# A fused decoder layer: self-attention with products of its weights, and per-head query and key normalisation on ScalarE

## What was changed

The weights of the self-attention are multiplied with each other once, ahead of the first tile: (Wq Wk^T) takes the place of Wq and Wk, and (Wv Wo), halved, takes the place of Wv and Wo. A tile then has one 512-wide projection, whose first half is transposed and multiplied with the transposed normed input (kept whole in a new tile) for the scores, and whose second half is multiplied with the probabilities and is already the output. The division by the sum of the softmax moves into the residual addition. In the cross-attention the squares of queries and keys are made a head at a time on ScalarE with their sum as a second result, and the scaling of the queries is made a head at a time on ScalarE, in four quarters. Some buffers are placed in another order, so the loads of the expert weights that go over them, and the load of `wq`, wait for other signals.

```diff
-        qkv_w = [sb(f"qkv_w{n}", [P, C, 3 * D], F32R) for n in (HI, LO)]
-        x_g, x_n, v = (sb(name, [P, D]) for name in ("x_g", "x_n", "v"))
+        qkv_w = [sb(f"qkv_w{n}", [P, C, 2 * D], F32R) for n in (HI, LO)]
+        x_g, x_n = (sb(name, [P, D]) for name in ("x_g", "x_n"))
         qk = sb("qk", [P, 2 * D])
+        v = qk[:, D:2 * D]
...
                 sp.wait_ge(sig["qk_projected"], TILES)
-                sp.wait_ge(sig["v_projected"], TILES)
-                sp.wait_ge(sig["q_projected"], 4 * TILES)
+                sp.wait_ge(sig["self_proj"], TILES)
+                sp.wait_ge(sig["q_biased"], 4 * TILES)
...
             def load_most_gate_up():
-                sp.wait_ge(sig["q_transposed"], 2 * TILES)
-                sp.wait_ge(sig["k_transposed"], TILES)
+                sp.wait_ge(sig["scored"], 2 * TILES)
...
             def ahead(i):
                 if i == 1:
+                    sp.wait_ge(sig["fused_made"], 1)
                     sp.dma_start(q_work[:, :].rearrange("p (c n) -> p c n", c=C), split3(wq))\
...
-            def square_keys(t):
-                pool.wait_ge(sig["k_biased"], t + 1)
-                nc.gpsimd.tensor_tensor(k2s[:, :, :], k2[:, :, :], k2[:, :, :], ALU.mult).then_inc(sig["k_squared"], 1)
-
-            def scale_queries(t):
-                pool.wait_ge(sig["q_rstd"], 2 * t + 2)
-                nc.gpsimd.tensor_tensor(q2s[:, half:, :], q2[:, half:, :],
-                                        q2_rs[:, half:].unsqueeze(2).to_broadcast([P, half, HD]),
-                                        ALU.mult).then_inc(sig["q_normed_b"], 1)
...
-                at(d, scale_queries)
                 at(a, power_x)
...
-                at(c, square_keys)
                 at(c, power_queries, 1)
...
-                product(bank_a[:, 1, :], xnt, lambda b, c: qkv_w[b][:, c, 0:2 * D]).then_inc(sig["qk_projected"], 1)
-                product(bank_a[:, 0, 0:D], xnt, lambda b, c: qkv_w[b][:, c, 2 * D:3 * D])\
-                    .then_inc(sig["v_projected"], 1)
+                product(bank_a[:, 1, :], xnt, lambda b, c: qkv_w[b][:, c, :]).then_inc(sig["qk_projected"], 1)
...
-                pe.wait_ge(sig["v_copied"], t + 1)
-                for c in range(2 * C):
+                for c in range(C):
...
-                    last = nc.tensor.matmul(bank_a[:, 1, 0:P], qkt[:, c, :], qkt[:, C + c, :], start=(c == 0),
+                    last = nc.tensor.matmul(bank_a[:, 1, 0:P], tt[:, c, :], xnf[:, c, :], start=(c == 0),
...
-                pe.wait_ge(sig["self_probs"], t + 1)
+                pe.wait_ge(sig["self_exp"], t + 1)
                 pe.wait_ge(sig["x1_lo"], t)
-                nc.tensor.transpose(bank_b[:, 0, 0:P], p1n[:, :], identity[:, :]).then_inc(sig["self_pt"], 1)
+                nc.tensor.transpose(bank_b[:, 0, 0:P], p1[:, :], identity[:, :]).then_inc(sig["self_pt"], 1)
 
             def self_attend(t):
                 pe.wait_ge(sig["self_pt_copied"], t + 1)
-                for c in range(C):
-                    last = nc.tensor.matmul(bank_b[:, 0, c * P:(c + 1) * P], v[:, c * P:(c + 1) * P], p1t[:, :],
-                                            start=True, stop=True)
-                last.then_inc(sig["self_out"], 1)
-
-            def self_output(t):
-                if isinstance(t, int) and t == 0:
-                    pe.wait_ge(sig["small_loaded"], 16 * SMALL)
-                pe.wait_ge(sig["self_ot"], t + 1)
-                for c in range(C):
-                    last = nc.tensor.matmul(bank_b[:, 0, 0:D], o1t[:, c, :], o_w[:, c, :], start=(c == 0),
-                                            stop=(c == C - 1))
-                last.then_inc(sig["self_proj"], 1)
+                nc.tensor.matmul(bank_b[:, 0, 0:D], p1t[:, :], v, start=True, stop=True).then_inc(sig["self_proj"], 1)
...
             def query_transpose(t, n):
-                pe.wait_ge(sig["q_normed_b" if n else "q_normed_a"], t + 1)
-
+                pe.wait_ge(sig["q_normed_b" if n else "q_normed_a"], 2 * t + 1)
                 if n:
                     pe.wait_ge(sig["qt_copied"], 2 * t + 1)
                 else:
                     pe.wait_ge(sig["k_biased"], t + 1)
                     pe.wait_ge(sig["v2_copied"], t + 1)
                 for h in range(half):
+                    if h == half // 2:
+                        pe.wait_ge(sig["q_normed_b" if n else "q_normed_a"], 2 * t + 2)
                     last = nc.tensor.transpose(bank_c[:, h // 4, (h % 4) * P:(h % 4 + 1) * P], q2s[:, n * half + h, :],
                                                identity[:, :])
                 last.then_inc(sig["q_transposed"], 1)
...
-                at(c, self_output)
...
+            def fuse():
+                pe.wait_ge(sig["qkv_loaded"], 16)
+                for n, target in enumerate((bank_c[:, 0, :], bank_c[:, 1, :], bank_d[:, 0, :])):
+                    for k in range(C):
+                        for c in range(C):
+                            last = nc.tensor.transpose(target[:, k * D + c * P:k * D + (c + 1) * P],
+                                                       qkv_parts[:, c, n * D + k * P:n * D + (k + 1) * P], identity[:, :])
+                    last.then_inc(sig["fused_turned"], 1)
+                pe.wait_ge(sig["fused_copied"], 3)
+                pe.wait_ge(sig["o_loaded"], 16)
+                for c in range(C):
+                    for k in range(C):
+                        nc.tensor.matmul(bank_d[:, c, 0:D], turned[0][:, k, c * P:(c + 1) * P], turned[1][:, k, :],
+                                         start=(k == 0), stop=(k == C - 1))
+                    for k in range(C):
+                        last = nc.tensor.matmul(bank_d[:, c, D:2 * D], turned[2][:, k, c * P:(c + 1) * P], o_w[:, k, :],
+                                                start=(k == 0), stop=(k == C - 1))
+                last.then_inc(sig["fused_made"], 1)
+
             pe.wait_ge(sig["identity_made"], 1)
+            fuse()
...
             def square_queries(t, g):
                 act.wait_ge(sig["q_biased"], 4 * t + g + 1)
-                nc.scalar.activation(q2s[:, 4 * g:4 * g + 4, :], q2[:, 4 * g:4 * g + 4, :], ACT.Square)\
-                    .then_inc(sig["q_squared"], 1)
+                for h in range(4 * g, 4 * g + 4):
+                    last = nc.scalar.activation(q2s[:, h, :], q2[:, h, :], ACT.Square, accum_out=q2_ss[:, h:h + 1])
+                last.then_inc(sig["q_squared"], 1)
+
+            def square_keys(t):
+                act.wait_ge(sig["k_biased"], t + 1)
+                if not (isinstance(t, int) and t == 0):
+                    act.wait_ge(sig["k_transposed"], t)
+                for g in range(KV):
+                    last = nc.scalar.activation(k2s[:, g, :], k2[:, g, :], ACT.Square, accum_out=k2_ss[:, g:g + 1])
+                last.then_inc(sig["k_squared"], 1)
+
+            def scale_queries(t, quarter):
+                act.wait_ge(sig["q_rstd"], 2 * t + quarter // 2 + 1)
+                for h in range(4 * quarter, 4 * quarter + 4):
+                    last = nc.scalar.activation(q2s[:, h, :], q2[:, h, :], ACT.Copy, scale=q2_rs[:, h:h + 1])
+                last.then_inc(sig["q_normed_b" if quarter // 2 else "q_normed_a"], 1)
 
             def x_high(t):
+                copy("xn_full", flat(xnf[:, :, :]), bank_a[:, 0, 0:D], "xn_transposed", t + 1)
                 copy("xn_hi", flat(xnt[HI][:, :, :]), bank_a[:, 0, 0:D], "xn_transposed", t + 1)
...
-            def copy_v(t):
-                copy("v_copied", v[:, :], bank_a[:, 0, 0:D], "v_projected", t + 1)
-
             def copy_qkt(t):
-                copy("qkt_copied", flat(qkt[:, :, :]), bank_a[:, 0, :], "qk_transposed", t + 1)
+                copy("qkt_copied", flat(tt[:, :, :]), bank_a[:, 0, 0:D], "qk_transposed", t + 1)
 
             def copy_self_probs(t):
                 copy("self_pt_copied", p1t[:, :], bank_b[:, 0, 0:P], "self_pt", t + 1)
-
-            def copy_self_out(t):
-                copy("self_ot", flat(o1t[:, :, :]), bank_b[:, 0, 0:D], "self_out", t + 1)
...
                 at(b, copy_qk)
-                at(b, copy_v)
+                at(d, scale_queries, 2)
+                at(b, copy_qkt)
+                at(d, scale_queries, 3)
                 at(f, route_exp)
-                at(b, copy_qkt)
                 at(d, copy_keys)
...
                 at(d, cross_out_high, 0)
+                at(c, square_keys)
+                at(c, scale_queries, 0)
+                at(c, scale_queries, 1)
                 at(e, copy_x2)
                 at(c, copy_queries, 0)
-                at(b, copy_self_out)
...
+            for n, source in enumerate((bank_c[:, 0, :], bank_c[:, 1, :], bank_d[:, 0, :])):
+                act.wait_ge(sig["fused_turned"], n + 1)
+                nc.scalar.activation(flat(turned[n]), source, ACT.Copy, scale=0.5 if n == 2 else 1.0)\
+                    .then_inc(sig["fused_copied"], 1)
```

(82 more changed lines are left out.)

## The program it belongs to

```python
x_norm = (x - mu) / jnp.sqrt(var + EPS) * gamma + beta
q = x_norm @ qkv[:, :KEY]; k = x_norm @ qkv[:, KEY:2 * KEY]; v = x_norm @ qkv[:, 2 * KEY:]
scores = jnp.einsum('bsk,btk->bst', q, k) * scale        # causal mask, softmax
out = (attn @ v) @ o_proj + x                             # then x = layernorm(x + out)
...
q = _rmsnorm((hidden_states @ Wq + bq).reshape(b, s, 16, 128).transpose(0, 2, 1, 3), qn_w)
k = _rmsnorm((encoder_hidden_states @ Wk + bk).reshape(b, se, 4, 128).transpose(0, 2, 1, 3), kn_w)
v = (encoder_hidden_states @ Wv + bv)
scores = jnp.einsum('bhsd,bhed->bhse', q, k) * scale + attention_mask[:, None, :, :]   # softmax, @ v, @ Wo
```

## Baseline

| | |
|---|---|
| time, median of 3 runs | 1635.71 us (1635.6 to 1641.42) |
| profiled execution, time | 1635.38 us |
| profiled execution, span | 1633.6 us |
| busy: TensorE, VectorE, GpSimd, ScalarE | 89%, 78%, 65%, 42% |
| 270 to 470 us: busy TensorE, VectorE, GpSimd, ScalarE | 193.61, 175.69, 146.16, 91.69 us |
| 270 to 470 us: granted TensorE clock, share of full | 1.00 |
| 1000 to 1070 us, between the stages: busy TensorE, granted clock | 38.32 us, 0.70 |
| chain that ended last: TensorE, VectorE | 44%, 30% |
| one 128x512 square of the queries on ScalarE (x128) | 630 ns |
| one 128x1024 sum of query squares on VectorE in a step at 327.95 us | 1.21 us |

### One profiled run, no edit

The page is one execution under the profiler, slowest core; times in us unless marked ns, Lnnn a source line. Parts: engine busy times, 40 slices in busy tenths (PEclk is TensorE's granted clock), DMA queues, the critical chain, the costliest instruction groups (busy, mean ns, idle before and its releaser), DMA issues.

```text
span 1633.6 us, 34749 instructions
## 1 busy us (share of the span) xinstructions
PE 1455.7 (89%) x9744; PEld 1201.5 (74%) x9744; DVE 1270.5 (78%) x3827; ACT 693.6 (42%) x1526; POOL 1060.3 (65%) x1023
## 2 busy tenths in 40 slices
PE   3799999999999989999999998559999999998685
PEld 2688888888888878888888877446777777776453
DVE  3688888888888888888888888445787887655586
ACT  3344444444444444444444443123444444443453
POOL 3447776776776766776776775436777777777221
PEclk8899999999999999999999999679999999999899
DMA  7332322322322311211211215858788877784896
GB/s 272 105 126 73 106 99 77 106 92 87 114 75 94 113 49 56 82 56 52 83 59 52 77 59 126 314 160 250 237 250 256 246 237 245 239 250 121 346 422 261
DMA packets 182291, 250.08 MB, mean 153 GB/s; under 512 B 30796, under 2 KB 158873, under 8 KB 177700
## 3 DMA queue, kind: packets, MB, share of 16 engines
q1 hardware_dynamic: 148500, 173.38, 33.8%
q0 software_dynamic: 27648, 69.28, 11.4%
q10 hardware_dynamic: 6032, 6.13, 1.1%
HBM read 138.03 MB, written 119.02 MB: 157 GB/s over the span
## 4 chain that ended last, share of the span: by engine, by line
PE 44%; DVE 30%; issue 10%; DMA 8%; POOL 4%; ACT 2%; SPq 1%; DVEq 0%; ACTq 0%; POOLq 0%
PE bank_g L1595 8%; PE bank_c L596 7%; PE bank_y L1614 5%; PE bank_x L1577 5%; DVE q_ss L1001 5%; DMA results<-expert_out_scratch 4%; PE bank_a L596 4%; PE bank_d L742 4%; PE bank_c L707 3%; PE bank_c L689 3%; DMA expert_out_scratch<-y,target 2%; DVE q_work L1024 2%; DVE q_work L1014 2%; DVE o2t L931 2%; DVE stage_b L1043 2%
## 5 line engine op out<-in xcount | busy, mean ns | idle before, releaser
L1536 POOL DMA_INDIRECT expert_out_scratch<-y,target x320 | 316.0, 987 | 123.1 <-issue 85.2
L556 POOL DMA_INDIRECT slot_scratch<-xrow x256 | 271.9, 1062 | 187.9 <-DVE xrow L1172 116.4
L596 PE MATMUL bank_c<-wq_w,x1t 128*128 128x512 f32 x768 | 192.6, 403 | 15.3 <-DVE q_work L1014 11.8
L1595 PE MATMUL bank_g<-gu,x_turned 128*128 (+1 forms) x1408 | 194.3, 281 | 8.9 <-issue 4.8
L742 PE MATMUL bank_d<-wo_w,o2t 128*128 128x256 f32 x1536 | 194.0, 286 | 2.0 <-DVE o2t L931 2.0
L742 PEld LDWEIGHTS bank_d<-wo_w,o2t 128*128 128x128 f32 x1536 | 188.2, 194 | 2.7 <-DVE o2t L931 2.7
L1595 PEld LDWEIGHTS bank_g<-gu,x_turned 128*128 128x128 f32 x1408 | 172.7, 193 | 20.3 <-issue 18.6
L501 POOL TENSOR_TENSOR q_rs<-q_ve,minus_half 128x8 f32<-128x8 f32 x64 | 137.3, 2146 | 76.3 <-DVE q_ve L1003 72.5
L1651 ACT ACTIVATE x_turned<-bank_x 128x512 f32<-128x512 f32 x176 | 105.1, 597 | 188.2 <-PE bank_x L1577 177.9
L596 PEld LDWEIGHTS bank_c<-wq_w,x1t 128*128 128x128 f32 x768 | 144.2, 193 | 54.1 <-DVE q_work L1014 20.7
L815 ACT ACTIVATE q_work<-q_work 128x512 f32<-128x512 f32 x128 | 80.6, 630 | 171.5 <-DVE q_work L1014 171.2
(11 more groups left out here) (237 smaller groups left out, 3221.1 us busy)
## 6 DMA issues: line engine op xcount, KB each, us to landing
x_rows<-slot_scratch SPq DMA_DIRECT2D x320, 136.0 KB
results<-expert_out_scratch SPq DMA_DIRECT2D x32, 1152.0 KB, 10.3
slot_scratch<-zeros SPq DMA_DIRECT2D x16, 816.0 KB, 4.5
dp<-in_down SPq DMA_DIRECT2D x161, 64.0 KB, 9.3
slot_scratch<-zeros SPq DMA_DIRECT2D x8, 1088.0 KB, 9.6
gu<-in_gate_up SPq DMA_DIRECT2D x11, 768.0 KB, 9.2
expert_out_scratch<-y,target POOLq DMA_INDIRECT x320
token_row_scratch<-xrow SPq DMA_DIRECT2D x32, 136.0 KB, 1.8
```

The lines of the kernel that those rows point to most:

```text
L556: nc.gpsimd.indirect_dma_start(out=slot_d[:, :], out_offset=bass.IndirectOffsetOnAxis(ap=xrow[slot][:, SLOT8 + k:SLOT8 + k + 1].bitcast(U3 ...
L596: last = nc.tensor.matmul(target, left[a][:, c, :], right(b, c), start=(n == 0 and c == 0), stop=(n == len(PASSES) - 1 and c == C - 1))
L1536: nc.gpsimd.indirect_dma_start(out=y_d[:, :], out_offset=bass.IndirectOffsetOnAxis(ap=target[n % 8][:, j:j + 1], axis=0), in_=y[s % 4][:, ...
L1595: mm = nc.tensor.matmul(bank_g[:, s % 2, j * P:(j + 1) * P], xt[s % 2][:, j, c, :], w, start=(c == 0), stop=(c == C - 1))
```

## Expected

In-order ScalarE was taken to set the pace: transposes 3.2 us later, 0.9 us given back, so about 2.3 us a tile, 74 us for 32, plus some 5 us for weight products, rounded down: 1710 us, between 1625 and 1775.

## Timing with the edit

New time over old: 1.0661, so slower.

The changed kernel takes 1748.7 us, median of 8 runs (1745.43 to 1752.49), against 1641.45 us for the kernel before beside it: a ratio of 1.0661, with a 95% interval of 1.0639 to 1.0683. It is slower by some 107 us.

A forecast was written before the change was run, and what follows sets the result against it.

The forecast's parts named there:

- The price of a scaled copy: Query scaling on ScalarE: a 128x128 scaled copy was put at 0.17 us back to back, 2.7 us for 16.
- The price of a square with its sum: Query and key squares on ScalarE: 0.39 us each, as for an Exp with a sum; 7.8 us for 20 heads.
- the 0.2 us at which I expected a faster kernel: Rival on ScalarE's squares with sums: at only 0.2 us each, step 1.5 us shorter, about 1590 us; chance of faster 0.17.
- The place on the path: ScalarE's in-order work ahead of the query transposes: they end 15.7 us after the query projection begins, 3.2 us later.
- the 0.9 us: From the first query transposes' end to the scores: ScalarE has less ahead of it, so 0.9 us per tile is given back.
- The saved 2 us of TensorE: TensorE loses output product, value projection and half the transposes, about 2 us per tile, which turn into waiting.
- The start: Ahead of the first tile: forming the products of the weights adds some 5 us, once.

## Afterwards

### Why the prediction was right

The forecast was 1710 us, between 1625 and 1775, slower with a chance of 0.76; measured were 1748.7 us against 1641.45. The mechanism was right. Two of its prices were wrong in opposite directions, which cancel by luck, and one effect was missing, the clock of TensorE. A tile grew by 3.48 us on the average where 2.3 us were forecast; with TensorE's new wait filled by useless transposes it grew by 2.46 us.

**The main cause.** ScalarE works in order, and the change put 20 squares with their sums and 16 scaled copies, each only 128 wide, into its order ahead of what TensorE waits for. In the changed kernel's trace the key squares take 1.2 us and eight scaled copies 2.44 us right ahead of the first query transposes, so TensorE idles 2.88 us there, and eight more copies (1.26 and 1.27 us) stand ahead of the scores. With the scaling alone put back on VectorE and GpSimd the kernel took 1680.0 us; with the squares alone put back, 1704.55 us; with both, 1645.87 us. The scaling is the larger part. That it costs so much lies in its form, a head at a time and with an operand for each: with the scaling left out and its 16 copies made four wide ones, still on ScalarE and behind the same waits, the kernel took 1655.77 us, 93 us less than the changed kernel.

**The price of a scaled copy (the term that was too small).** I took 0.17 us for each, 2.7 us for 16, from a copy without a scale. They measured 0.293 us from one to the next (2.44 us for eight, the last of them 0.39 us long), 4.7 us for the 16. Left with a constant in place of the scale they took 0.20 us (1.70 us for eight, the last 0.30 us long), and the kernel 1701.32 us, 47 us less, so the scale operand is a good part of the price. The Trainium skill, "ScalarE: Activation LUTs", section "What ACT_TABLE_LOAD costs", states 186 ns plus 0.833 ns per element for an activation, 93 ns more for an operand with one value per partition, and an overlap of 93 ns between neighbours; an estimate by that page is 386 ns for one scaled copy, 293 ns from one to the next. The trace agrees: 392 ns (the median of 512 copies) and 293 ns, and 301 ns for a copy without the operand.

**The price of a square with its sum (the term that was too large).** I took 0.39 us, from an Exp with a bias operand. The squares, with no such operand, came every 0.293 us (so the key squares from 332.00 to 332.88 us, three steps from one reading of the accumulator to the next), 5.9 us for 20 in place of 7.8, and not the 0.2 us at which I expected a faster kernel. The query squares ended 8.2 us after the query projection began, where I had forecast 8.9. The two errors nearly cancel: 10.5 us were forecast for squares and scaling, 10.6 measured.

**The place on the path.** I forecast that the first transposes would end 15.7 us after the query projection begins; it was 16.25 us, against 12.91 before (I had read 12.5). The step that failed is the next one: I gave back 0.9 us between there and the scores, and it became 1.04 us longer (8.07 against 7.03 us). For this tile that is 4.38 us in all, on the average of the tiles 3.48 us, where I had forecast 2.3. (A tile of the kernel before takes 30.43 us on the average; the 29.6 us that I read are one step, and the sum does not use them.) With TensorE's wait filled by useless work the two stretches of a tile took 15.79 and 7.09 us: the first is then what I forecast, and the second still gives nothing back. So the 0.9 us were wrong by themselves, and the rest of the excess, some 0.5 and 1.0 us, goes with the clock.

**What I had not reckoned with: the clock.** I left TensorE's idle time without a consequence. Behind its 2.88 and 0.51 us of waiting the granted clock was 0.59 for 3.75 us, a mixture of the two levels of 2.4 and 1.2 GHz: four transposes took 1.12 us, about as long as eight at the full clock (1.09 us), and the projection of the next tile, which ScalarE's copies wait for, 2.50 us. With the wait filled by 20 transposes whose result nobody reads the clock stayed at 0.99 between 270 and 870 us (0.95 without), these took 0.66 and 1.63 us, and the kernel took 1718.09 us: some 27 (by the ratios to the kernel before) to 31 (by the times) of the 107 us were the clock. The clock fell behind shorter waits too: with the squares alone put back TensorE waited 1.71 and 0.51 us at that place, the projection behind took 2.81 us, and the clock between 270 and 870 us was 0.96. The Trainium skill, "TensorE: Matmul & The Clock Gate", section "What's actually happening", says that the array's clock falls to the lower level when the engine has been idle; the trace agrees, with 1.00 up to 334.30 us, in the wait, and 0.59 from 335.45 us on.

**The saved 2 us of TensorE.** I said that they would turn into waiting, and they did, and not only behind ScalarE. With the products of the weights alone the kernel took 1645.87 us, a ratio of 1.0037 (1.0017 to 1.0058). From its first to its second query transposes TensorE took 5.52 us there (309.23 to 314.75) and 5.53 us before (301.37 to 306.90), although its work between them is less. It arrives early and meets GpSimd, whose powers, keys and half of the query scaling take 6.5 us in a row. VectorE is level with GpSimd: the change has put the residual addition ahead of the copy of the logits, TensorE waited 0.89 us for that copy in the same tile, and the key transposes that it held up ended 0.06 us before GpSimd did. Which of the two would hold TensorE alone was not tried. The clock fell as well, to 0.97 between 270 and 870 us (1.00 before). GpSimd had been that close all along: in the kernel before its half of the scaling ended at 306.77 us, and TensorE began on it at 306.89. The changed kernel takes the scaling away from it, which was sensible, and gives it to an engine on which it costs more than the wait.

**The start.** I put the products ahead of the first tile at 5 us; the first cross-attention came 4.2 us later in the changed kernel and 7.5 us later with the products alone.

**What stays open.** The pieces do not add up exactly, since each edit moves the waits and the clock with them: 69 us for the scaling and 44 us for the squares make 113, where both together gave 103. How much of the scaling's 69 us is the clock was not measured by itself; with the scaling put back the clock was even lower, 0.93 from 270 to 870 us, and why was not tried; TensorE then waited 1.90 us in a tile for the logits.

### What to carry to other kernels

Work moved off a busy engine to one that is 46% busy (91.69 of 200 us) can still set the pace, if it lands in an in-order queue right ahead of what another engine waits for: look at the position, not at the share. Price a split by the trace's time from one piece to the next, for the same kind of operands: an instruction with a small tile is mostly its own fixed cost (a plain copy of 128x128 took 0.30 us, one four times as wide 0.62 us), and an operand per partition adds to it (0.39 us for the small one). When TensorE gets a new idle time of some microseconds in each turn of a loop, look at the granted clock behind it, and before removing work from an engine, look who arrives next: here GpSimd was done only 0.1 us before TensorE came for its result, and an earlier TensorE waited for it.

### What the runs showed of the hardware that I had not expected

- A square of 128x128 with a sum, whose accumulator is read by an instruction of its own (0.19 us), lets the next square start after 0.29 us, as soon as a scaled copy without any sum does (0.29 us).
- 20 useless transposes per tile, 2.35 us of TensorE's time, made the kernel 27 to 31 us faster; the granted clock rose from 0.95 to 0.99.
- The time of 128x512 in one plain copy (0.52 us from one to the next, 1.14 us for two) is less than that of two scaled copies of 128x128 (0.59 us), a quarter as wide each.
